# Causal attention: the value products of two key tiles back to back, with four probability buffers instead of three

**Trace summary.** One profiled execution on the slowest core, in us unless ns is written; L12 is line 12 of the kernel. 1 busy time (PEld: TensorE's weight loads), 2 busy tenths in 40 slices (PEclk: granted clock), 3 DMA queues, 4 the chain that ended last, 5 costly groups with the idle time before them and its releaser, 6 DMA issues. The chain is left out here.

```text
span 2093.8 us, 35213 instructions
## 1 busy us (share of the span) xinstructions
PE 1835.7 (88%) x10110; PEld 1094.4 (52%) x10110; DVE 1163.5 (56%) x3271; ACT 895.9 (43%) x1918; POOL 438.9 (21%) x443
## 2 busy tenths in 40 slices
PE   3899998998998989989999688884999999999991
PEld 2234444443443434434443377774677776867771
DVE  4777676776776767766775366654142233124207
ACT  1265565664665655656666232222223313232320
POOL 4345211211111112211111212210120121022105
PEclk9699899998999988989998799985999999999995
DMA  3454222242322222332220000002120121021003
GB/s 60 67 86 66 43 32 33 32 53 31 43 32 33 32 33 32 50 41 36 32 32 1 13 1 0 0 1 65 57 57 1 56 56 53 3 56 57 1 1 120
DMA packets 59302, 78.37 MB, mean 37 GB/s; under 512 B 10386, under 2 KB 35348, under 8 KB 59124
## 3 DMA queue, kind: packets, MB, share of 16 engines
q1 hardware_dynamic: 56052, 69.92, 20.2%
q0 software_dynamic: 3072, 6.30, 1.5%
HBM read 31.75 MB, written 6.29 MB: 18 GB/s over the span
## 5 line engine op out<-in xcount | busy, mean ns | idle before, releaser
L595 ACT ACTIVATE prob<-score_ps 128x512 f32<-128x512 f32 (+3 forms) x1152 | 530.4, 489 | 437.4 <-PE score_ps L753 423.6
L662 DVE CUSTOM_DVE_ANT_0 max_ps<-max_ps,mask 128x128 f32<-128x128 f32 (+3 forms) x768 | 371.2, 500 | 138.5 <-PE max_ps L736 104.7
L753 PE MATMUL score_ps<-qs,ks 98*128 98x512 bf16 (+3 forms) x1152 | 391.3, 348 | 53.1 <-issue 21.2
L736 PE MATMUL max_ps<-ks,qs 96*128 96x512 bf16 (+3 forms) x1152 | 386.9, 344 | 26.6 <-DVE maxima L662 10.8
L666 DVE TENSOR_REDUCE maxima<-max_ps 128x1 f32<-128x512 f32 x384 | 264.4, 688 | 98.8 <-PE max_ps L736 98.6
L753 PEld LDWEIGHTS score_ps<-qs,ks 98*128 98x128 bf16 x1152 | 117.3, 103 | 381.6 <-ACT prob L595 272.5
L1381 ACT ACTIVATE act_h<-fc_ps,fcb 128x512 f32<-128x512 f32 x192 | 132.3, 689 | 392.2 <-PE fc_ps L1570 392.2
L542 POOL TENSOR_SCALAR_AFFINE_SELECT prob<-prob 128x512 f32<-128x512 f32 x192 | 122.1, 636 | 791.7 <-ACT prob L595 791.6
L1585 PE MATMUL z_ps<-pj,act_h 128*128 128x192 f32 x1536 | 253.2, 327 | 7.6 <-ACT act_h L1381 5.1
L771 PE MATMUL o_ps<-prob,v 128*17 128x512 f32 (+3 forms) x2304 | 251.7, 507 | 4.4 <-POOL prob L542 3.7
L1585 PEld LDWEIGHTS z_ps<-pj,act_h 128*128 128x128 f32 x1536 | 249.2, 190 | 10.4 <-issue 10.3
(11 more groups left out here) (165 smaller groups left out, 2027.5 us busy)
## 6 DMA issues: line engine op xcount, KB each, us to landing
qs<-part SPq DMA_DIRECT2D x144, 128.0 KB
ks<-part SPq DMA_DIRECT2D x144, 128.0 KB
pj<-in_pj_w SPq DMA_DIRECT2D x16, 576.0 KB, 5.8
fc_raw<-in_fc_w SPq DMA_DIRECT2D x16, 384.0 KB, 3.7
fc_raw<-in_fc_w SPq DMA_DIRECT2D x32, 192.0 KB, 3.9
out_rows<-nrm SPq DMA_DIRECT2D x8, 768.0 KB, 3.9
qs<-shift_row SPq DMA_DIRECT2D x96, 4.0 KB
pjb<-in_pj_b SPq DMA_DIRECT2D x16, 96.0 KB, 6.3
```

What stands on the lines that cost most here:

```text
L595: act.activation(prob[:, w["before"].get("BLOCK", 0) % PROBS, w["h"], c:HALF], score_ps[:, w["before"].get("SCORE", 0) % 2, c:HALF], ACT.E ...
L662: dve.tensor_tensor_reduce(out=max_ps[:, n % MAX_BANKS, 0:keys], in0=max_ps[:, n % MAX_BANKS, 0:keys], in1=mask[:, HALF - keys:HALF], scal ...
L736: pe.matmul(max_ps[:, n % MAX_BANKS, 0:keys], qs[0:STACK, w["g"], w["h"], P * w["t"]:P * (w["t"] + 1)], ks[0:STACK, w["g"], w["h"], HALF * ...
L753: pe.matmul(score_ps[:, w["before"].get("SCORE", 0) % 2, c:HALF], ks[:, w["g"], w["h"], P * w["kt"]:P * (w["kt"] + 1)], qs[:, w["g"], w["h ...
```

**Timings so far.**

| what | us |
| --- | --- |
| median of three runs | 2094.33 |
| span of the profiled execution | 2093.8 |
| TensorE busy in the span | 1835.7 (88%) |
| 350 to 500 us: TensorE, VectorE, ScalarE busy | 135.72, 101.53, 84.05 of 150 |
| same stretch: granted TensorE clock | 0.93 of full speed |
| 1100 to 1180 us, with the last unit: TensorE, ScalarE busy | 69.75, 44.11 of 80 |
| waits of TensorE from 200 to 1100 us: for the exponential, before a score | 11.5 in 32 waits |
| the same: for VectorE's maxima, before a maximum matmul | 9.8 in 14 waits |

**Reference program.**

```python
q, k, v = (_split_heads(einsum("bsd,od->bso", x, W)) for W in (Wq, Wk, Wv))
scores = jnp.einsum("bhid,bhjd->bhij", q, k) * norm
scores = jnp.where(causal, scores, -jnp.inf)
attn = jax.nn.softmax(scores, axis=-1)
out = jnp.einsum("bhij,bhjd->bhid", attn, v)
```

**Patch.** The value products are issued two at a time, so the product of every even block comes one block later than before; that of every odd block stays where it was. A fourth probability buffer is added.

```diff
-PROBS, MAX_BANKS = 3, 3
+PROBS, MAX_BANKS, TOGETHER = 4, 3, 2
...
 def values(o, lag):
 
-    while len(o.waiting) > lag:
-        what = o.waiting.pop(0)
-        o.add("VALUE", **what)
-        if diagonal(what["half"], what["kt"]):
-            o.tally("DIAGONAL")
-        if what["last"]:
-            o.add("EVAC", g=what["g"], half=what["half"])
+    while len(o.waiting) >= lag + TOGETHER:
+        for what in o.waiting[:TOGETHER]:
+            o.add("VALUE", **what)
+            if diagonal(what["half"], what["kt"]):
+                o.tally("DIAGONAL")
+            if what["last"]:
+                o.add("EVAC", g=what["g"], half=what["half"])
+        del o.waiting[:TOGETHER]
```

**Forecast.** The prediction took TensorE to bound the attention stage: 24 us saved by double products, less 7 us of stalls on exponentials and 5 us in the last unit, 12 us off. It gave 2082 us, between 2066 and 2098.

**Effect.** The kernel now needs 3.0% more time.

The changed kernel took 2153.05 us (median of four runs, 2145.8 to 2161.61) against 2094.48 us for the kernel before on the same chip: a ratio of 1.0297, with a 95% interval of 1.0265 to 1.033. It is 3% slower, some 58 us.

A forecast was written before the change was run, and what follows sets the result against it.

The forecast's parts named there:

- TensorE bounds the attention stage, so its own stream decides: Attention stage: TensorE is busy 135.72 of 150 us, so the end moves by what its own stream gains or loses.
- A double product saves 0.17 us, 144 times, 24 us in all: Value products: a second right behind the first saves the way in and half the fixed part, 24 us in all.
- the fixed 0.13 us: Value product on TensorE: the part of its time that does not grow with columns, about 0.13 us; half was to be saved.
- Runs of eight stall on the exponentials, 7 us: Scores in runs of eight fall behind ScalarE's exponentials: 0.14 us in two wide runs of each of 24 units, 7 us lost.
- The 0.30 us stall: Score runs before the change: TensorE's stall of 0.30 us, claimed to end a run of four.
- In the last unit of four heads ScalarE starves, 5 us: Last unit, without maxima: ScalarE sets the pace and starves during the double product, about 0.8 us six times, 5 us lost.
- The fourth buffer has no price: Probability buffers: the fourth keeps ScalarE from waiting for probabilities; no cost was put in the sum.
- The strongest way to be slower: Attention: second product saves nothing, longer score runs stall on exponentials; 2119 us at worst, 2104 if side work hides part; slower 0.17.
- the predicted 12 us: Whole kernel: the net gain claimed, 24 us saved by double products less 12 us of stalls and starving.

**Why the prediction was wrong.**

It gave 2082 us, faster by 12; measured were 2153 us, slower by 58.

- **TensorE bounds the attention stage, so its own stream decides.** Right as a reading of before (135.72 of 150 us busy), and too narrow as a rule: the step that failed is that the sum was made of TensorE's matmuls and ScalarE's exponentials alone. VectorE, busy for 101.53 of the same 150 us, was in no term, though it already held TensorE up (9.8 us in 14 waits between 200 and 1100 us) and only three PSUM banks of maxima stand between the two.
- **A double product saves 0.17 us, 144 times, 24 us in all.** The saving was right in kind, its size too low and its count a little too high. Two products of 512 columns in a row took 1.84 us, against 2 x 0.98 us and 0.10 us for a second way in: 0.22 us saved, since nearly all of the fixed 0.13 us goes and not half of it. The number of new pairs is 136, as the kernel before had one at the end of each of eight batches. TensorE's work, its time without waits and at full clock, fell by 4.2 us a batch (here and below the mean of five batches' length in the middle of the attention, 139.8 us before and 147.2 after), 0.25 us for each of its 17 new pairs, about 34 us in all. With one score and one maximum between the two products 3.4 us of these 4.2 were gone. The Trainium skill (TensorEngine Tiling (Array Packing), Key Properties) says that a change of the tiling mode drains TensorE; the trace agrees so far as that about 0.10 us on the way in and 0.12 us on the way out is saved between full matmuls and 17-column strips; that all of it is the drain is not shown.
- **Runs of eight stall on the exponentials, 7 us.** In the changed kernel no clear growth shows: waits ahead of scores were 6.3 us a batch before and 6.2 after. The 0.30 us stall that the sum was built on was taken to stand at the end of a run of four scores; it stands ahead of the third. With VectorE's maxima cut to 128 columns the waits for exponentials did grow, by some 0.9 us a batch (7.0 to 7.9), about the 7 us that the sum had; the waits on VectorE may have hidden them in the changed kernel, which is not shown.
- **In the last unit of four heads ScalarE starves, 5 us.** Not seen: from its first score to its last value product it took 42.8 us before and 41.0 after, with 20.5 and 10.2 us at the lower clock; with the maxima cut, and 20.5 us at the lower clock in both orders, 43.6 and 43.6 us.
- **The fourth buffer has no price.** Right: alone it took 2093.65 us beside 2091.16, ratio 0.9992 (0.995 to 1.0033).
- **The strongest way to be slower** was put on products that save nothing and on exponentials, 2119 us at the worst. Products in a row did save, and the exponentials did not make the loss: it came from elsewhere, and was larger.
- **The clock** was in no term. It cost 5.2 us a batch more than before, as much as the added waits on maxima (4.8 us).

The main cause is that the products' bunching feeds VectorE in bursts. While TensorE does two products, up to 1.84 us at full clock, VectorE gets no score tile for the maxima and runs dry (idle for 1.15 us in one such place, and for 0.20 us there before); then eight maxima come in a row, faster than it reduces them (one in 0.45 us against 0.65 us for a wide one), three banks fill up, and TensorE waits. That cost 4.8 us a batch ahead of maximum matmuls and 1.2 us ahead of the transposes of the next batch's rows, which also come from VectorE. It is shown by cutting VectorE's maxima to 128 columns: with that the new order took 2048.33 us and the old one 2049.48 us, a ratio of 0.9994, where they had been 1.0297 apart. It is also shown from the other side: with a score and a maximum between the two products, so that inside a batch none is adjacent but they stay bunched, the kernel took 2157.34 us, as slow as the change. Taking the loss away did not bring the predicted 12 us either: the new order with cut maxima is 1.15 us faster than the old one, within the spread of four runs each (2038.82 to 2056.52, and 2044.47 to 2055.24), as other waits and a lower clock behind the attention take back what the products save.

That the clock's share follows from these waits is made likely by the same runs: lower-clock spells inside the middle batches, away from the loop's turns, were 30.7 us before, 75 us after and 68 us with one score and one maximum between the products, where TensorE waited on VectorE, and 0 and 3.4 us with the maxima cut, in the old order and the new, where it hardly did. No run held the waits and moved the clock alone, so the split of the loss into waits and clock rests on the traces' arithmetic.

Open is the 5 to 6 us that the experts' part lost with the double products, with full maxima (914.2 us, from 908.4) and with maxima cut to 128 columns (910.9 us, from 905.7): its code is the same and its granted clock lower (0.91, from 0.93), in one profile of each.

**What to carry to other kernels.**

On a bound engine's stream, ask of every regrouping what the other engines get while the longer block runs, and how fast they can take what comes behind it: the buffers between must hold the difference, for each engine that is fed from the stream, not only for the one whose buffer the change touches. An engine that is busy for two thirds of the time can still be what holds up the bound one, if its work comes in bursts. And short pauses in TensorE's stream can be paid twice, once as waits and once in its clock: look at the granted clock right behind them.

**What the runs showed of the hardware.**

- The clock fell behind short pauses: with waits of 0.57, 0.18 and 0.40 us in 3.5 us, TensorE busy for 2.43 us of them, the next 3.4 us were granted 0.50, and it came back to 1.00 behind them.
- The value product of four 17-column strips takes 0.21 us for 128 columns by the starts in the kernel before, so 0.43 us for each of its two recorded passes over 512 (4 x 0.21 / 2), all four strips side by side (the four start within 0.02 us of each other, and the next four 0.43 us later). A second product right behind follows with no gap: two of 512 columns hold TensorE for 1.84 us. What it saves is a way in from full-array matmuls and a way out to them, about 0.22 us together.
- VectorE's maxima cost the unchanged kernel more than its waits say: cut to 128 columns they gave 42 us (2091.16 to 2049.48), where the listed waits on maxima in the five middle batches are 8.2 us, 1.6 us a batch. By the distances of starts they are 5.5 us a batch: the list counts from the modelled end of a matmul and leaves out most of a short pause. The rest is clock and work for VectorE elsewhere, not told apart here.
